# A DLRM tower on one core: a PSUM bank for each of the first block's lookups, and three gather chunks that wait for lookups

## What was changed

`look_bank` gives the first block's lookups 0 to 6 the banks `look`, `mlp`, the four of `prod`, and `look` again, so of the first block only the last lookup waits for a read. ScalarE rounds the second table ahead of placing the dense features, and from then on rounds two tables ahead of its reads. Tile 0's chunks are turned after the fourth lookup (first chunk), the fifth (second) and the seventh (the last three). GpSimd's third, fourth and fifth chunk of tile 0 wait until 4, 6 and 7 lookups are full. Later blocks use `look` as before.

```diff
+LOOKUPS_BEFORE = {2: 4, 3: 6, 4: 7}
+FIRST_TURNS = {3: (0,), 4: (1,), 6: (2, 3, 4)}
...
+        def look_bank(v):
+            if v in (0, NS - 1) or v >= NS:
+                return look
+            if v == 1:
+                return mlp
+            return prod[(v - 2) // SEG_BANKS][:, (v - 2) % SEG_BANKS * BANK:((v - 2) % SEG_BANKS + 1) * BANK]
...
                     q = NC * t + k
+                    if t == 0 and k in LOOKUPS_BEFORE:
+                        gp.wait_ge(look_full, LOOKUPS_BEFORE[k])
...
-                                     look[:, 0:BS], ACT.Copy)\
+                                     look_bank(v)[:, 0:BS], ACT.Copy)\
...
             round_table(0)
+            round_table(1)
             place_dense(0)
             for k in range(NS):
-                if k + 1 < NS:
-                    round_table(k + 1)
+                if k + 2 < NS:
+                    round_table(k + 2)
                 empty_lookup(k)
-                if 1 <= k <= NC:
-                    empty_turn(0, k - 1)
+                for c in FIRST_TURNS.get(k, ()):
+                    empty_turn(0, c)
...
-                if v:
+                if v == NS - 1:
+                    pe.wait_ge(look_read, 1)
+                elif v >= NS:
                     pe.wait_ge(look_read, v)
...
-                        last = nc.tensor.matmul(look[:, 0:BS], part[:, k, c * D:(c + 1) * D], onehot[v % 2][:, c, :],
+                        last = nc.tensor.matmul(look_bank(v)[:, 0:BS], part[:, k, c * D:(c + 1) * D], onehot[v % 2][:, c, :],
...
                 look_up(k)
-                if 1 <= k <= NC:
-                    turn_rows(0, k - 1)
+                for c in FIRST_TURNS.get(k, ()):
+                    turn_rows(0, c)
```

## The computation

```python
e = stack([tbl_f[ids[:, f]] for f in range(26)], axis=1)      # 2048 x 26 x 128; seven tables have 1000 rows
combined = concatenate((x[:, None, :], e), axis=1)            # 2048 x 27 x 128, x is the dense input
inter = einsum('bfd,bgd->bfg', combined, combined)[:, iu, ju] # 351 pairs of features, iu < ju
h = concatenate([x, inter, x], axis=1)                        # 2048 x 607
h = maximum(h @ W_top1 + b_top1, 0)                           # 512 wide
h = maximum(h @ W_top2 + b_top2, 0)                           # 256 wide
y = h @ W_top3
```

## Baseline

| | before |
|---|---|
| Median of three runs | 419.21 us |
| The profiled execution: its time, and its span | 418.69 us, 416.8 us |
| TensorE matmul, busy | 371.2 us (89%) |
| GpSimd, busy | 289.8 us (70%) |
| ScalarE, busy | 221.1 us (53%) |
| VectorE, busy | 220.3 us (53%) |
| Chain that ended last | POOL 69%, issue 22%, PE 5%, DMA 2% |
| GpSimd's idle time before its gathers | 96.5 us, 92.4 of it "issue" |

### Its profile

One profiled execution on the slowest core, in us unless ns is written; L12 is line 12 of the kernel. 1 busy time (PEld: TensorE's weight loads), 2 busy tenths in 40 slices (PEclk: granted clock), 3 DMA queues, 4 the chain that ended last, 5 costly groups with the idle time before them and its releaser, 6 DMA issues.

```text
span 416.8 us, 8030 instructions
## 1 busy us (share of the span) xinstructions
PE 371.2 (89%) x3104; PEld 356.4 (85%) x3104; DVE 220.3 (53%) x603; ACT 221.1 (53%) x452; POOL 289.8 (70%) x311
## 2 busy tenths in 40 slices
PE   0396999999999999989999999989999999977996
PEld 0386999989998998989998999979989999967885
DVE  4499667274745548272754638272763738130422
ACT  2255667464565736464663756365563655464541
POOL 4777777777777777777777777777777777777100
PEclk9999999999999999999999999999999999998999
DMA  7976633233322332322232323323232322112000
GB/s 168 264 198 154 159 89 83 71 76 72 83 76 65 85 74 77 78 64 82 72 90 61 80 72 79 85 64 83 71 86 67 77 58 55 54 53 56 15 0 2
DMA packets 24935, 34.36 MB, mean 82 GB/s; under 512 B 8808, under 2 KB 18552, under 8 KB 24898
## 3 DMA queue, kind: packets, MB, share of 16 engines
q0 software_dynamic: 9728, 19.94, 18.8%
q1 hardware_dynamic: 13090, 13.76, 13.2%
q10 hardware_dynamic: 2080, 0.16, 0.4%
HBM read 33.82 MB, written 0.01 MB: 81 GB/s over the span
## 4 chain that ended last, share of the span: by engine, by line
POOL 69%; issue 22%; PE 5%; DMA 2%; DVE 1%; POOLq 0%; ACT 0%
POOL rows L248 69%; PE prod L456 2%; DMA ids<-in_gather_ids 1%; PE mlp L485 1%; PE prod L535 1%; PE mlp L474 1%; DMA rows<-in_tbl,ids 1%; DVE table L352 0%; PE turn L541 0%; POOLq L80 0%; PE mlp L476 0%; DVE h L366 0%; PE look L466 0%; PE turn L440 0%; DVE pairs L362 0%
## 5 line engine op out<-in xcount | busy, mean ns | idle before, releaser
L248 POOL DMA_INDIRECT rows<-in_tbl,ids x304 | 289.0, 951 | 96.5 <-issue 92.4
L283 ACT ACTIVATE diag<-prod 32x216 f32<-32x216 f32 x256 | 87.4, 341 | 144.3 <-PE prod L456 142.1
L343 DVE TENSOR_SCALAR onehot<-wanted,row_no 125x256 fp32r<-125x256 int32 x448 | 140.9, 385 | 29.2 <-PE look L429 29.0
L429 PE MATMUL look<-onehot,table_hi 125*128 125x256 f32 x448 | 117.1, 298 | 21.6 <-DVE table_lo L391 16.2
L456 PE MATMUL prod<-feats 128*128 128x108 f32 x1024 | 124.7, 275 | 5.5 <-ACT feats L268 4.7
L456 PEld LDWEIGHTS prod<-feats 128*128 128x128 f32 x1024 | 119.5, 192 | 7.4 <-ACT feats L268 6.3
L429 PE MATMUL look<-onehot,table_lo 125*128 125x256 f32 x448 | 112.4, 287 | 0.0
L429 PEld LDWEIGHTS look<-onehot,table_hi 125*128 125x128 f32 x448 | 87.5, 195 | 22.8 <-issue 22.8
L366 DVE TENSOR_SCALAR h<-mlp,b_sb 128x128 f32<-128x128 f32 x90 | 26.0, 345 | 147.1 <-PE mlp L476 100.5
L429 PEld LDWEIGHTS look<-onehot,table_lo 125*128 125x128 f32 x448 | 87.8, 196 | 0.0
L268 ACT ACTIVATE feats<-turn 128x512 f32<-128x512 f32 (+1 forms) x80 | 81.5, 1057 | 4.1 <-PE turn L440 3.0
(11 more groups left out here) (39 smaller groups left out, 88.5 us busy)
## 6 DMA issues: line engine op xcount, KB each, us to landing
wanted<-in_small_ids SPq DMA_DIRECT2D x56, 128.0 KB, 3.3
rows<-in_tbl,ids POOLq DMA_INDIRECT x304
feats<-in_tbl SPq DMA_DIRECT2D x7, 448.0 KB
dense<-in_dense_rows SPq DMA_DIRECT2D x16, 64.0 KB, 3.1
w_sb<-in_w_pairs SPq DMA_DIRECT2D x1, 702.0 KB
w_sb<-in_w SPq DMA_DIRECT2D x1, 512.0 KB
feats<-in_tbl SPq DMA_DIRECT2D x7, 52.0 KB
w_sb<-in_w_dense SPq DMA_DIRECT2D x1, 256.0 KB, 9.8
```

Source lines behind the costliest of these rows:

```text
L248: gp.indirect_dma_start(rows[:, q % SLOTS_OF_ROWS, f * D:(f + 1) * D], None, large_tables[g + f], bass.IndirectOffsetOnAxis(ap=ids[:, t, g ...
L283: last = nc.scalar.activation(diag[t % 2][W * i:W * (i + 1), s * SEG_GROUPS * SLOTS:(s + 1) * SEG_GROUPS * SLOTS], prod_part(prod[s % 2], ...
L343: made = nc.vector.tensor_scalar(onehot[v % 2][:, c, :], wanted[v % WANTED][0:CP, :], row_no[:, c:c + 1], None, ALU.is_equal)
L429: last = nc.tensor.matmul(look[:, 0:BS], part[:, k, c * D:(c + 1) * D], onehot[v % 2][:, c, :], start=(c == 0 and part is table_hi), stop= ...
```

## On the chip

New time over old: 1.0345, so slower.

The changed kernel takes 433.39 us (431.35 to 437.92) against 419.18 us for the kernel before; the ratio is 1.0345, 95% interval 1.0309 to 1.0381. It is slower by 3.45%, about 14.2 us.

The account below looks back on a forecast made before the run. The prediction took GpSimd's stream of gathers to bound the kernel: 419.2 us before plus 12.7 us of delay at the fifth chunk is about 432 us. It predicted 431.5 us, range 427.5 to 435 us.

Parts of the forecast that it names:

- GpSimd's stream bounds the kernel: GpSimd's gathers, one every 1.25 us until 386.19 us, never wait for a slot; delaying them 1 us delays the end 1 us.
- The fifth chunk starts near 39.8 us: Tile 0: fourth chunk starts at 34.8 us with the sixth lookup, fifth four gathers later, against 27.05 us: 12.7 us late.
- VectorE paces the lookups at 3.75 us: First block's lookups: one-hot 2.52 us plus table rest 1.23 us each; earlier rounding brings lookups about 3.5 us sooner.
- Separate banks save little: First block's lookups: separate banks save little, since VectorE paces the lookups; no size given.
- The sum, 419.2 + 12.7: Whole kernel: time before, 419.2 us, plus the fifth chunk's delay of 12.7 us, about 432 us.
- The rival: TensorE's own work sets the pace, its row waits absorb the delay: about 420 us; chance of within 0.5% was 0.03.

## Review

### Why the prediction was right, and where it was off by steps

The main cause: GpSimd issues 304 gathers one after the other, 1.25 us apart, and the kernel ends some 31 to 32 us after the last one starts. The change made this stream stand 11.99 us ahead of tile 0's third chunk until the fourth lookup was full; the gathers themselves took 1.1 us longer in sum (290.1 against 289.0 us). Nothing later lets it catch up, so the last gather started at 398.81 us instead of 386.19 us. Without the three waits, banks and turns as changed, the kernel took 419.12 us, against 419.18 us before and 433.39 us changed; and a single wait for three lookups, added to the kernel before and nothing else, took it to 433.12 us. The waits make the loss; banks and order make none of it.

Point by point:

- *GpSimd's stream bounds the kernel, and a microsecond there is one at the end.* Right. In the changed kernel and the six variants that were run, whose last gather started between 384.64 and 406.00 us, the span ended 32.1 or 32.2 us behind it.
- *The fifth chunk starts near 39.8 us, 12.7 us late.* It started at 39.90 us, and 12.6 us of delay reached the last gather. The size was right, the way there was not. The prediction had the third chunk done early and the fourth chunk's wait for the sixth lookup (34.8 us) set it. In the run the third chunk's wait did nearly all: it lasted until 27.97 us, one gather of that chunk took 1.75 us, and so the fourth chunk's wait held only 0.16 us more. With the third chunk's wait alone the kernel took 432.79 us. The fourth chunk started at 33.99 us, 0.8 us before the forecast, and lost that again because one of its gathers took 1.86 us. Gathers longer than 0.94 us were no term of the forecast, so that it met the start of the fifth chunk to 0.1 us is luck.
- *VectorE paces the lookups at 3.75 us, and they come 3.5 us sooner.* The sixth was read 4.5 us sooner. The pace was taken from rows in which GpSimd was issuing; while GpSimd stood still, a one-hot took 2.19 instead of 2.52 us. The held gathers helped the lookups a little.
- *Separate banks save little.* Right. With one bank and the waits kept, the third chunk started 1.6 us later (29.60 against 27.97 us). With no waits, banks and order together changed nothing (ratio 0.9996, 0.9972 to 1.0020): no gather of tile 0 then waits for a lookup.
- *The sum, 419.2 + 12.7.* It took the tail as unchanged, and that is the step that failed: the tail grew from 30.6 to 32.1 us, which is most of the distance from 431.5 to 433.39 us. In the changed kernel TensorE waited 2.33 us for the last rows and the next layer's 16 matmuls took 3.05 us, at a granted clock of 0.62; before it waited 0.76 us and they took 1.95 us, at 1.00. The tail is not strictly the wait's doing: without the waits those matmuls took 1.95 us as before, but a later group of 24 took 4.39 us instead of 2.94 us (granted clock 0.64 instead of 1.00), and the tail was 32.2 us long as well. Against that kernel the tail is no part of the loss: its first gather started at 4.26 us, the changed kernel's at 5.43 us, and from first gather to last it took 380.38 against 393.38 us. What holds against either kernel is the longer stream, 12.9 or 13.0 us; the rest of the 14.1 us is a longer tail against the kernel before (1.5 us, less 0.2 us of an earlier start), and a later start against the kernel without waits (1.2 us). What makes the clock fall in one place or another of the tail stays open.
- *The rival, that TensorE's own work sets the pace and its waits take up the delay (about 420 us).* Fell. TensorE's waits for rows did not shrink after 60 us but grew from 14.2 to 18.3 us. TensorE's half clock from 40 to 50 us (granted clock 0.50, before 1.00) was real, but went away with the waits.

### What to carry to other kernels

Ask first whether the engine that is to wait can ever catch up. An engine that shows only "issue" between its instructions from first to last has no slack, however low its busy share (70% here), and a wait on it is paid in full at the end. Waits on one such stream do not add: the fifth chunk's wait, for seven lookups, held nothing in the full change and alone still took the kernel to 430.58 us, so removing one wait of several can show nothing while each is enough to make the loss.

### What the runs showed of the hardware

Gathers and VectorE's instructions can hold each other up. With all lookups back in one bank and the waits kept, four gathers ended at 32.34, 35.59, 38.82 and 41.52 us (start plus duration), and the one-hots beside them at 32.22, 35.46, 38.70 and 41.41 us: each gather ended 0.11 to 0.13 us behind the last of the eight instructions, having taken 2.4 to 2.94 us instead of 0.94 us. This agrees with the Trainium skill, "SBUF — State Buffer", section "A bandwidth-pool intuition that's wrong (but worth ruling out)", which has a DMA issued by GpSimd end about 115 ns after the VectorE instruction that blocks it; here eight instructions in a row held each gather. In other places the gathers kept 0.94 us and the one-hot took longer: in the changed kernel a gather started at 32.59 us, within a one-hot that took 2.52 instead of 2.19 us. The start times do not tell who waits, as the four held gathers had started 0.09 to 0.62 us ahead of their one-hots; what decides it is not shown.

The subtraction with two SBUF inputs (`table_lo`) holds up a gather as well, with another signature. Two rows of VectorE's timeline in the changed kernel, and then the gathers beside them:

```profile
30.26 1.21 DVE L407 TENSOR_TENSOR table_lo<-feats,table_hi 125x1024 fp32r<-125x1024 f32 x1
...
33.83 1.21 DVE L407 TENSOR_TENSOR table_lo<-feats,table_hi 125x1024 fp32r<-125x1024 f32 x1
```

```profile
30.53 1.75 POOL L263 DMA_INDIRECT rows<-in_tbl,ids  x1 [0.30 <-issue]
...
33.99 1.86 POOL L263 DMA_INDIRECT rows<-in_tbl,ids  x1 [0.46 <-PE prod L447]
```

The gathers that started at 30.53 and at 33.99 us ended at 32.28 and 35.85 us, 0.81 us after the subtractions' ends at 31.47 and 35.04 us, as if held near their beginning and then run to the end. The Trainium skill, "SBUF — State Buffer", section "Who interferes with whom", has a VectorE instruction with two SBUF inputs contend with a GpSimd instruction that reads SBUF; these rows agree, as a gather reads its row numbers from SBUF (`ids`). A gather that started 0.02 us behind a subtraction, at 13.79 us, was not held: it took 0.95 us, and the subtraction 1.27 us. The collisions differ from kernel to kernel: 289.0 us of gathers before, 290.1 us in the change, 295.4 us with one bank. Whether they also make the changed kernel's wider spread (431.35 to 437.92 us) is not shown, as only one execution of it has a trace.
